# Row masks by accumulating DMAs, the norm on VectorE, and another end for the last batch in a masked graph attention

**Trace summary.** How to read it: one execution, slowest core, us unless ns; L and a number is a source line. 1 busy time by engine, 2 the same in 40 slices (tenths; PEclk the granted TensorE clock), 3 DMA queues, 4 the chain that set the end, 5 groups by cost and what they waited for, 6 DMA issues and landing times.

```text
span 719.1 us, 18444 instructions
## 1 busy us (share of the span) xinstructions
PE 695.0 (97%) x5416; PEld 665.9 (93%) x5416; DVE 562.0 (78%) x1297; ACT 529.0 (74%) x1018; POOL 566.9 (79%) x702
## 2 busy tenths in 40 slices
PE   7799999999999999999999999999999999999794
PEld 6699999999999999999999999999999999999694
DVE  4787888778697887878778787877879788786564
ACT  5687787777777777878778778777877778686564
POOL 2656579697896979879797997979889697987971
PEclk9999999999999999999999999999999999999898
DMA  4985757679676685857667585676857558584612
GB/s 133 301 235 172 178 169 201 195 196 231 177 211 192 169 246 162 252 164 191 221 158 239 165 248 170 183 218 184 243 163 214 191 165 260 151 223 144 162 41 89
DMA packets 149730, 136.77 MB, mean 190 GB/s; under 512 B 84160, under 2 KB 133312, under 8 KB 149696
## 3 DMA queue, kind: packets, MB, share of 16 engines
q1 hardware_dynamic: 148384, 136.35, 66.6%
q10 hardware_dynamic: 1312, 0.01, 0.1%
HBM read 100.67 MB, written 16.78 MB: 163 GB/s over the span
## 4 chain that ended last, share of the span: by engine, by line
PE 92%; POOL 3%; DVE 2%; issue 1%; ACT 1%; DMA 0%; SPq 0%; POOLq 0%; DVEq 0%
PE ps_o L857 50%; PE ps_scores L835 28%; PE ps_sT L820 7%; PE ps_x L845 4%; PE ps_sT L821 3%; POOL y L440 1%; POOL bits L423 1%; DVE ax_lo L660 1%; DMA t_cols<-in_L_gnn_t_rel_dram 0%; DVE xT_lo L657 0%; ACT ax_hi L515 0%; PE ps_o L867 0%; ACT leaky L542 0%; ACT xT_hi L513 0%; POOL x_hi L429 0%
## 5 line engine op out<-in xcount | busy, mean ns | idle before, releaser
L857 PE MATMUL ps_o<-x_hi,pT_hi 128*128 128x258 f32 x1024 | 299.7, 293 | 5.2 <-POOL x_lo L431 5.2
L857 PE MATMUL ps_o<-x_hi,pT_lo 128*128 128x258 f32 x1024 | 290.9, 284 | 0.0
L857 PE MATMUL ps_o<-x_lo,pT_hi 128*128 128x258 f32 x1024 | 289.9, 283 | 0.0
L542 ACT ACTIVATE leaky<-ps_scores,steep_c 128x256 f32<-128x256 f32 (+2 forms) x192 | 111.7, 584 | 159.4 <-PE ps_scores L835 156.9
L423 POOL TENSOR_SCALAR bits<-adj_rows 128x1024 bf16<-128x1024 int32 x128 | 140.4, 1097 | 92.5 <-PE ps_sT L821 74.9
L857 PEld LDWEIGHTS ps_o<-x_hi,pT_hi 128*128 128x128 f32 x1024 | 194.8, 190 | 6.7 <-POOL x_lo L431 5.4
L857 PEld LDWEIGHTS ps_o<-x_lo,pT_hi 128*128 128x128 f32 x1024 | 195.5, 191 | 0.6
L857 PEld LDWEIGHTS ps_o<-x_hi,pT_lo 128*128 128x128 f32 x1024 | 194.5, 190 | 0.0
L651 DVE TENSOR_TENSOR pT_lo<-probs,pT_hi 128x1024 fp32r<-128x1024 f32 x128 | 174.9, 1366 | 18.8 <-ACT pT_hi L507 11.1
L507 ACT ACTIVATE pT_hi<-probs 128x1024 fp32r<-128x1024 f32 x128 | 134.6, 1052 | 12.4 <-PE ps_o L857 12.4
L431 POOL TENSOR_TENSOR x_lo<-x_rows,x_hi 128x256 fp32r<-128x256 f32 x128 | 128.8, 1006 | 10.7
(11 more groups left out here) (84 smaller groups left out, 937.4 us busy)
## 6 DMA issues: line engine op xcount, KB each, us to landing
adj_rows<-in_adj_dram SPq DMA_DIRECT2D x128, 512.0 KB, 4.4
x_prep<-in_x_dram SPq DMA_DIRECT2D x64, 256.0 KB, 3.0
x_rows<-in_x_dram SPq DMA_DIRECT2D x64, 256.0 KB, 3.0
out_dram<-y SPq DMA_DIRECT2D x30, 512.0 KB, 3.3
maskT<-bits SPq DMA_TRANSPOSE x128, 3.2
out_dram<-y SPq DMA_DIRECT2D x1, 768.0 KB, 3.7
out_dram<-y SPq DMA_DIRECT2D x1, 256.0 KB, 3.4
a_cols<-in_L_gnn_a_rel_dram ACTq DMA_DIRECT2D x2, 2.5 KB, 3.6
```

Source lines behind the costliest of these rows:

```text
L542: act.activation(blocks_of_row(half, row, column, count), ps_scores[:, score_bank(n), 0:count * P].rearrange("p (c i) -> p c i", i=P), ACT ...
L857: last = pe.matmul(ps_o[:, q % 2, 0:DS], left[:, q % 2, a, :], right[:, half, a, :], start=(a == 0 and m == 0), stop=(a == TILES - 1 and m ...
```

**Starting point.**

| | before |
|---|---|
| time, median of 3 runs | 721.78 us (721.42 to 722.04) |
| time of the profiled execution | 721.21 us |
| its span | 719.1 us |
| TensorE matmuls busy | 695.0 us (97%), 5416 instructions |
| VectorE busy | 562.0 us (78%) |
| ScalarE busy | 529.0 us (74%) |
| GpSimd busy | 566.9 us (79%) |
| granted TensorE clock, mean | 0.991 |
| HBM read, written | 100.67 MB, 16.78 MB |
| chain that ended last | PE 92%, POOL 3%, DVE 2%, issue 1%, ACT 1% |

**Task.**

```
e     = leaky_relu(einsum('bid,bjd,d->bij', x, x, a_rel[0]) + c, 0.2)   # c: one number from the time terms
alpha = softmax(where(adj == 1, e, -9e15), axis=-1)
x     = layernorm(x + einsum('bij,bjd->bid', alpha, x), axis=-1)        # eps 1e-5, no scale or bias
```

**Patch.**

- For tile c of a batch (c from 2 to 7) a DMA issued by GpSimd adds the tile's `bits` to blocks 0 to c-2 of its row of scores in SBUF (`accum_op=ALU.add`), three tiles ahead of GpSimd's own step, once VectorE has taken the column masks that read those blocks. TensorE waits for that DMA and transposes these blocks with no mask matmul; only block c-1 keeps it. Semaphores for the new DMAs are added.
- VectorE applies the norm of every batch, four tiles in each of two steps (places 5 and 6), in place of GpSimd. GpSimd runs the range check one step earlier than the factors (place 3).
- For the last batch GpSimd computes the factors in two parts, with three operations each (mean, variance, power), VectorE applies all eight tiles, and the last range check follows the factors.

```diff
 BITS_SLOTS = 4
 MASK_SLOTS = 2
 
-APPLIED = [(), (), (), (), (), (0, 1, 2), (3, 4, 5), (6, 7)]
+APPLIED = [(), (), (), (), (), (0, 1, 2, 3), (4, 5, 6, 7), ()]
 
 LAST_PARTS = [(0, 6), (6, 8)]
-POOL_APPLIES = [(4, 5), (6,)]
-ACT_APPLIES = [(0, 1, 2, 3), (7,)]
 PAIR = 16
 
 
...
             steps(sp, step, -PREP, ALL)
 
             for k, (first, last) in enumerate(LAST_PARTS):
-                sp.wait_ge(applied, ALL - TILES + sum(len(tiles) for tiles in POOL_APPLIES[:k + 1]))
-                sp.wait_ge(applied_by_act, sum(len(tiles) for tiles in ACT_APPLIES[:k + 1]))
+                sp.wait_ge(last_applied, last)
                 sp.dma_start(out_blocks[:, ALL - TILES + first:ALL - TILES + last, :], y[:, 1, first:last, :]).then_inc(out_stored[1], 16)
             for stored, stores in zip(out_stored, STORES):
                 sp.wait_ge(stored, 16 * stores)
...
                           (sT_ready, (j - BITS_SLOTS) // TILES * (TILES - 1) + (j - BITS_SLOTS) % TILES, 2 * (TILES - 1)))
                 pool.tensor_scalar(bits[:, j % BITS_SLOTS, :], adj_rows[:, j % ADJ_SLOTS, :], -1.0, MASKED, ALU.add, ALU.mult).then_inc(bits_ready, 1)
 
+            def mask_row(q, loop):
+
+
+                c, half = q % TILES, q // TILES % 2
+                if c < 2:
+                    return
+                until_all(pool, loop, (bits_ready, q + 1, PAIR), (masked_ready, q - 1, PAIR))
+                pool.dma_start(blocks_of_row(half, c, 0, c - 1), bits[:, q % BITS_SLOTS, 0:(c - 1) * P].rearrange("p (a j) -> p a j", j=P),
+                               accum_op=ALU.add).then_inc(row_mask_added[q % BITS_SLOTS], 16)
+
             def split_x(g, loop):
                 half, c = g // TILES % 2, g % TILES
                 until_all(pool, loop, (x_rows_loaded[g % PAIR // 2], 16 * (g // PAIR + 1), 16),
...
                 until(pool, x_hi_ready, g + 1, loop, PAIR)
                 pool.tensor_tensor(x_lo[:, half, c, 0:D], x_rows[:, g % PAIR, :], x_hi[:, half, c, 0:D].bitcast(F32),
                                    ALU.subtract).then_inc(x_lo_ready, 1)
-
-            def apply_norm(g, loop, part=0):
-                half, c = g // TILES % 2, g % TILES
-                if loop is None and g >= ALL - TILES:
-                    pool.wait_ge(last_norm_ready, 1 + part)
-                else:
-                    until_all(pool, loop, (norm_ready, g // TILES + 1, 2))
-                pool.tensor_scalar(y[:, half, c, :], y[:, half, c, :], rstd[:, half, c:c + 1], shift[:, half, c:c + 1],
-                                   ALU.mult, ALU.add).then_inc(applied, 1)
 
             def normaliser(n, loop):
                 half = n % 2
...
                 until_all(pool, loop, (norm_step, 3 * n + 3, 6))
                 pool.tensor_scalar(shift[:, half, :], shift[:, half, :], -1.0 / D, None, ALU.mult).then_inc(norm_ready, 1)
 
+            def normaliser_of_last(part):
+
+                first, last = LAST_PARTS[part]
+                pool.wait_ge(y_ready, ALL - TILES + last)
+                pool.tensor_scalar(shift[:, 1, first:last], row_sums[:, TILES + first:TILES + last], -1.0 / D, None, ALU.mult).then_inc(last_mean_ready, 1)
+                pool.wait_ge(squared_ready, ALL - TILES + last)
+                pool.tensor_scalar(squared[:, 1, first:last], squared[:, 1, first:last], 1.0 / D ** 3, EPS, ALU.mult, ALU.add).then_inc(last_var_ready, 1)
+                pool.wait_ge(last_var_ready, part + 1)
+                pool.tensor_tensor(rstd[:, 1, first:last], squared[:, 1, first:last], minus_half[:, first:last], ALU.pow).then_inc(last_norm_ready, 1)
+
             def check_batch(n, loop):
 
                 half = n % 2
                 batch_inv, peak, sums = inv[:, half * TILES:(half + 1) * TILES], neg_max[:, half:half + 1], squared[:, half, :]
-                until_all(pool, loop, (inv_ready, (n + 1) * TILES, PAIR), (check_step, 8 * n, 16))
+                until_all(pool, loop, (inv_ready, (n + 1) * TILES, PAIR), (squared_ready, (n + 1) * TILES, PAIR), (check_step, 8 * n, 16))
                 pool.tensor_scalar(bounded[:, 0:TILES], batch_inv, INV_LOW, INV_HIGH, ALU.max, ALU.min).then_inc(check_step, 1)
                 pool.tensor_scalar(bounded[:, TILES:2 * TILES], sums, SQUARES_LIMIT, None, ALU.min).then_inc(check_step, 1)
                 pool.tensor_scalar(bounded[:, 2 * TILES:], peak, -SCORE_LIMIT, SCORE_LIMIT, ALU.max, ALU.min).then_inc(check_step, 1)
...
                 pool.tensor_tensor(out_of_bounds[:], out_of_bounds[:], bounded[:], ALU.add).then_inc(check_step, 1)
 
             def step(q, loop):
+                if present(q + 3, loop):
+                    mask_row(q + 3, loop)
                 if present(q + CONVERTED, loop):
                     convert(q + CONVERTED, loop)
                 if present(q + SPLIT, loop):
                     split_x(q + SPLIT, loop)
+                if q % TILES == 3 and q // TILES < B and present(q - TILES, loop):
+                    check_batch(q // TILES - 1, loop)
                 if q % TILES == 4 and q // TILES < B and present(q - TILES, loop):
                     normaliser(q // TILES - 1, loop)
-                if q % TILES == 4 and q // TILES < B and present(q - TILES, loop):
-                    check_batch(q // TILES - 1, loop)
-                for c in APPLIED[q % TILES]:
-                    g = q - q % TILES - TILES + c
-                    if present(g, loop):
-                        apply_norm(g, loop)
 
             steps(pool, step, -PREP, ALL)
-            step(ALL, None)
-            for c in POOL_APPLIES[0]:
-                apply_norm(ALL - TILES + c, None)
-            step(ALL + 1, None)
-            for c in POOL_APPLIES[1]:
-                apply_norm(ALL - TILES + c, None, part=1)
+            for part in range(len(LAST_PARTS)):
+                normaliser_of_last(part)
             check_batch(B - 1, None)
 
         @block.scalar
...
                     act.activation(blocks_of_row(half, row, column, count),
                                    ps_scores[:, score_bank(n), 0:count * P].rearrange("p (c i) -> p c i", i=P), ACT.Relu,
                                    bias=steep_c[:, 0:1], scale=STEEP).then_inc(steep_ready, 1)
-
-            def apply_last(part):
-                act.wait_ge(last_norm_ready, 1 + part)
-                for c in ACT_APPLIES[part]:
-                    act.activation(y[:, 1, c, :], y[:, 1, c, :], ACT.Identity, bias=shift[:, 1, c:c + 1],
-                                   scale=rstd[:, 1, c:c + 1]).then_inc(applied_by_act, 1)
 
             def step(q, loop):
                 if q == -PREP + 1:
...
             step(ALL, None)
             step(ALL + 1, None)
             step(ALL + 2, None)
-            apply_last(0)
-            apply_last(1)
             act.wait_ge(flag_ready, 1)
             with act.If(act.value_load(flag[0:1, 0:1]) != 0):
                 general()
...
                                          in1=x_rows[:, q % PAIR, :], op0=ALU.mult, op1=ALU.add,
                                          accum_out=row_sums[:, q % PAIR:q % PAIR + 1]).then_inc(y_ready, 1)
 
-            def normaliser_of_last(part):
+            def apply_norm(g, loop):
+                half, c = g // TILES % 2, g % TILES
+                until_all(dve, loop, (norm_ready, g // TILES + 1, 2))
+                dve.tensor_scalar(y[:, half, c, :], y[:, half, c, :], rstd[:, half, c:c + 1], shift[:, half, c:c + 1],
+                                  ALU.mult, ALU.add).then_inc(applied, 1)
+
+            def apply_last(part):
                 first, last = LAST_PARTS[part]
-                sums, var = row_sums[:, TILES + first:TILES + last], squared[:, 1, first:last]
-                result = rstd[:, 1, first:last]
-                dve.wait_ge(squared_ready, ALL - TILES + last)
-                for k in range(NEWTON_OPS):
-                    newton_rsqrt(dve, k, result, var, newton_last[:, first:last]).then_inc(last_step, 1)
-                    dve.wait_ge(last_step, part * NEWTON_OPS + (k + 1))
-                dve.scalar_tensor_tensor(out=shift[:, 1, first:last], in0=sums, scalar=-1.0 / D, in1=result,
-                                         op0=ALU.mult, op1=ALU.mult).then_inc(last_norm_ready, 1)
+                dve.wait_ge(last_mean_ready, part + 1)
+                dve.wait_ge(last_norm_ready, part + 1)
+                for c in range(first, last):
+                    dve.tensor_scalar(y[:, 1, c, :], y[:, 1, c, :], shift[:, 1, c:c + 1], rstd[:, 1, c:c + 1], ALU.add, ALU.mult).then_inc(last_applied, 1)
 
             def step(q, loop):
                 if present(q - 2, loop):
...
                     lower_pT(q, loop)
                 if present(q + 2, loop):
                     mask_scores(q + 2, loop)
+                for c in APPLIED[q % TILES]:
+                    g = q - q % TILES - TILES + c
+                    if present(g, loop):
+                        apply_norm(g, loop)
 
             def find_suspects():
```

(24 more changed lines are left out.)

**Forecast.** The prediction took TensorE to bound the kernel where the change acts. From 721.8 us it took 20 for mask matmuls and 2 at the end, giving 700, and allowed 2 for new waits: 702 us, range 695 to 717.

**Effect.** The edit cost 7.9% of the run time.

The changed kernel takes 778.89 us (median; 778.24 to 780.34) against 721.91 us for the kernel before on the same chip: a ratio of 1.079 (95% interval 1.0774 to 1.0806), 57 us slower. The forecast was 20 us faster.

A forecast was written before the change was run, and what follows sets the result against it.

The forecast's parts named there:

- 0.3 us a tile and about 38 us for 128 tiles: On VectorE, already busy for 78%: 128 norm operations of perhaps 0.3 us, near 38 us, bunched in two steps of eight.
- I allow 2 us for waits that appear from this: Allowance of 2 us for new waits, after weighing the DMAs, GpSimd's lost applying and added DMA issue, and VectorE's 128 operations.
- 336 mask matmuls at 0.06 us each: On TensorE: 336 of 448 mask matmuls dropped, 0.06 us each, 20 us less, all of it on the path.
- TensorE bounds the kernel: Where the change acts, TensorE bounds the kernel: the chain of waits runs through PE for 92% of the span.
- The rival that the prediction held strongest: DMA engines saturate at about 105% of the span, PE waits for row masks: about 740 us; slower by over 0.2%: 0.14.
- the estimate of 19 points: DMA engines: about 43,000 more pieces add 19 points to 66.6% at the same mean, more if an accumulating piece costs double.
- the two steps of 5.5 us: Each accumulating DMA has about two steps of 5.5 us from its issue to the transpose that needs it.
- The end: After the last tiles: three small GpSimd operations replace VectorE's twelve, the check no longer follows an applied tile; about 2 us less.

**Why the prediction was wrong.**

**The main cause.** The change put a GpSimd instruction that has to wait for VectorE (the DMA that adds a row mask, after VectorE has masked the tile two before it) first in each GpSimd step, ahead of the conversion of adj, the split of x and the norm's factors. GpSimd's operations follow the order of the program in the trace, so it stood for 156.8 us in 48 waits, and that work came late; VectorE in turn waited for it, and TensorE for VectorE. With the DMA's issue moved behind the conversion and the split, and nothing else changed, the kernel took 737.3 us in place of 778.9. The same move was worth 30.0 us with VectorE's norm cut to one column of 256 (740.5 to 710.5) and 73.7 us with the norm back on GpSimd (802.2 to 728.5), so it costs whichever engine carries the norm. All these kernels have the same DMAs, so their traffic is not what the move gave back. How the lateness passes from GpSimd by way of VectorE to TensorE is read from the waits; what the runs show is that the place of the DMA makes it.

**The second cause.** The norm on VectorE. With every mask matmul put back and no accumulating DMA the kernel took 742.8 us, 21 us more than before. With the DMA moved, cutting the norm to one column brought 737.3 us down to 710.5. The prediction knew the work, called it 0.3 us a tile and about 38 us for 128 tiles; it took 90.3 us for the 120 tiles of batches 0 to 14 and 2.9 us for the last eight. VectorE applies those eight in 2.90 us (0.36 each) at the end, where GpSimd is mostly idle, but four in 3.34 us (0.84 each) in mid-kernel beside GpSimd. It was also bunched four in a row, ahead of operations that TensorE awaits (the batch maximum, `ax_lo`), so VectorE at 84% busy still held up TensorE.

Taken one by one, the four tiles of those 3.34 us began at 346.18, 347.18, 347.58 and 348.39 and took 1.08, 0.48, 0.89 and 1.13 us. The first and the last began about 0.1 us after the start of a conversion of adj on GpSimd (346.06 to 347.10, and 348.29 to 349.37) and ended about 0.15 us after its end. Over the kernel a tile took 0.40 to 2.01 us, half of them under 0.49. The Trainium skill, SBUF — State Buffer, "Who interferes with whom", says that a VectorE `tensor_scalar` in its two-port mode and a GpSimd instruction contend for one port pair, and that the later one blocks fully. The trace agrees at this place: each tile that began within a conversion lasted until the conversion was over.

**The step that failed** is "I allow 2 us for waits that appear from this", where "this" is the work that moved between GpSimd and VectorE. TensorE's idle time grew by 56 us, from 24.1 to 80.0. The prediction weighed each engine's load and left out the order of its queue: the diff shows `mask_row` as the first line of GpSimd's step, with a wait on VectorE's `masked_ready` in it. GpSimd's load itself hardly fell (566.9 to 558.2 us busy): 121 us of applying went and 107.3 us of DMA issue came, and its conversions rose from 140.4 to 173.7 us and its `x_hi` splits from 100.3 to 136.2 us.

**What held.** 336 mask matmuls at 0.06 us each, 20 us on TensorE's path: with idle time and lower clock taken off the span, TensorE's work fell by about 17 us, from 688.5 to 671.9. The size was near, and smaller than either loss. That TensorE bounds the kernel held only before: the chain that ended last has 92% of PE before and 21% after. With the DMA moved, the kernel with the DMAs took 5.5 us less than the one with the mask matmuls back (737.3 and 742.8, both with the norm on VectorE), so even then little of the 20 us reached the time.

**What the clock added.** The longer stops were paid twice. After a stop of 3.76 us the granted clock read 0.5 (the 1.2 GHz level) for 3.4 us, and the matmuls started 0.22 us apart in place of 0.12. The mean fell from 0.991 to 0.967, about 19 us over the span. With the masking DMA moved it was 0.993 again. The prediction had no term for it.

**The rival that the prediction held strongest was the wrong one.** It named full DMA engines, row masks that land late, and 740 us. The accumulating DMAs took 19.2% of the engines, as the estimate of 19 points had it, in 29,184 packets, not 43,000. They landed 2.7 to 5.8 us after issue, median 4.0, and TensorE waited for them once, for 0.3 us. The Trainium skill, DMA: Bandwidth & Descriptors, "Anatomy of one DMA — SWDGE (gpsimd) path", has a fit for one DMA on this path of 2.0 us plus its bytes over 436,000 (in us); for 384 KB that makes an estimate of 2.9 us. The median measured here for that size, beside the other traffic, is 4.7 us, within the two steps of 5.5 us that the prediction gave it.

**The end** gave 1 us of the 2 that the prediction took off for it: three GpSimd operations stand in place of VectorE's twelve short ones, but the power of the last two tiles alone takes 0.87 us, and the range check still comes behind it.

What stays open: the kernel with the DMA moved and one column applied took 710.5 us, 8 us above the forecast of 702. TensorE is idle for 31.5 us there (708.4 less 676.9), 7 us more than before; 6.2 us of it are waits for row masks, which now land up to 8.9 us after issue, and the rest was not taken apart. Nor was a spread of the norm at one tile a step tried. The best kernel with the whole norm and the new DMAs took 728.5 us (norm on GpSimd, DMA moved), still 7 us more than before.

**What to carry to other kernels.**

When work moves to an engine, read where in its queue the new wait stands and what waits behind it: an engine with 28% idle time can still be the one that makes everybody late, if it waits for an engine that waits for it. Put an instruction with a late condition behind the work that others need; in this kernel that one move was worth 30 to 74 us. Cost an operation on the engine it moves to with that engine's neighbours running, and take a long stop of TensorE as longer than it looks, since the clock may fall with it.

**What was not expected of the hardware.**

- The same VectorE operation (128x256 float32, SBUF to SBUF) took 0.36 us with GpSimd mostly idle and 0.84 us beside it, with single ones up to 2.01 us. GpSimd's split of x into `x_hi` took from 0.40 to 1.98 us, 0.44 us while VectorE applied the norm at 347 us; its power for eight numbers a partition took 1.75 us in mid-kernel, and for two numbers 0.87 us at the end.
- The issue of one accumulating DMA held GpSimd for 0.9 to 1.6 us (1.12 us on the mean), 107.3 us for 96, nearly the 121 us that moving the norm away had freed.
- After TensorE's stops the clock read 0.5 for 3.4 or 6.8 us at a time, eleven times ahead of the end. A stop of 4.41 us (to 256.83) had 6.8 us of it; of the five stops of 1.87 or 1.88 us two had 3.4 us (at 585.8 and 680.2) and three had none.
